# Scores as three float32r products with split operands, and eight row buffers in the first routing

**Profile.** One profiled execution on the slowest core, in us unless ns is written; L12 is line 12 of the kernel. 1 busy time (PEld: TensorE's weight loads), 2 busy tenths in 40 slices (PEclk: granted clock), 3 DMA queues, 4 the chain that ended last, 5 costly groups with the idle time before them and its releaser, 6 DMA issues.

```text
span 2540.0 us, 44118 instructions
## 1 busy us (share of the span) xinstructions
PE 2310.2 (91%) x15008; PEld 1473.2 (58%) x15008; DVE 1634.5 (64%) x3172; ACT 1435.4 (57%) x3465; POOL 1357.5 (53%) x1302
## 2 busy tenths in 40 slices
PE   3499579999999999999999999999999999997797
PEld 3467445665656565656655565565655555554575
DVE  6534246667676767676777776777777767665343
ACT  3322146666666666666666676666666666664221
POOL 5735445546464646564646565656564646453344
PEclk9999879999999999999999999999999999998898
DMA  7354211111111111111111111111111111110432
GB/s 229 113 180 155 69 54 51 42 52 52 52 51 53 52 51 51 51 51 51 51 51 51 53 57 55 47 55 47 55 47 55 46 55 47 51 47 30 134 121 70
DMA packets 101906, 170.30 MB, mean 67 GB/s; under 512 B 17360, under 2 KB 40272, under 8 KB 101392
## 3 DMA queue, kind: packets, MB, share of 16 engines
q1 hardware_dynamic: 91472, 144.59, 17.7%
q0 software_dynamic: 10240, 23.22, 2.6%
HBM read 36.38 MB, written 47.48 MB: 33 GB/s over the span
## 4 chain that ended last, share of the span: by engine, by line
PE 85%; ACT 3%; issue 3%; DVE 3%; DMA 2%; POOL 2%; SPq 1%; POOLq 0%; DVEq 0%; ACTq 0%
PE ps L842 19%; PE ps L855 19%; PE ps L870 19%; PE ps L831 6%; PE ps L762 6%; PE ps L775 6%; PE ps L891 4%; PE ps L883 2%; POOL slot_rows L429 1%; ACT xh L548 1%; PE ps L723 1%; DVE arena L1203 1%; ACT xa L540 1%; PE ps L750 1%; DMA slot_rows<-zeros 1%
## 5 line engine op out<-in xcount | busy, mean ns | idle before, releaser
L597 ACT ACTIVATE probs<-ps,negmax 128x512 f32<-128x512 f32 x1024 | 696.6, 688 | 309.2 <-DVE negmax L1196 308.8
L1196 DVE TENSOR_REDUCE negmax<-ps 128x2 f32<-128x1024 f32 x512 | 625.3, 1221 | 107.8 <-PE ps L842 95.6
L451 POOL TENSOR_TENSOR qk<-rope_t,rope 128x512 f32<-128x512 f32 x256 | 327.9, 1281 | 628.5 <-ACT rope_t L590 628.5
L1203 DVE COPY arena<-ps 128x512 f32<-128x512 f32 x512 | 351.9, 687 | 425.9 <-PE ps L855 425.9
L842 PE MATMUL ps<-qk 64*128 64x512 f32 x2048 | 585.4, 649 | 8.0 <-POOL qk L459 8.0
L855 PEld LDWEIGHTS ps<-ident,probs 128*128 128x128 f32 x4096 | 455.5, 142 | 221.6 <-issue 198.8
L855 PE MATMUL ps<-ident,probs 128*128 128x128 f32 x4096 | 551.4, 278 | 32.9 <-issue 31.4
L870 PE MATMUL ps<-arena,ckv 128*64 128x256 f32 x4096 | 498.8, 385 | 5.0 <-ACT arena L605 4.0
L870 PEld LDWEIGHTS ps<-arena,ckv 128*64 128x64 f32 x4096 | 271.6, 137 | 314.3 <-issue 185.2
L455 POOL TENSOR_TENSOR rope_t<-rope_t,rope 128x512 f32<-128x512 f32 x256 | 327.4, 1279 | 166.3 <-DMA rope_t<-rope_t 166.3
L605 ACT COPY arena<-ps 128x512 f32<-128x512 f32 x512 | 300.1, 586 | 174.8 <-PE ps L855 174.8
(11 more groups left out here) (114 smaller groups left out, 2061.3 us busy)
## 6 DMA issues: line engine op xcount, KB each, us to landing
rope_t<-rope_t SPq DMA_DIRECT2D x512, 128.0 KB, 2.0
stack<-parts SPq DMA_DIRECT2D x64, 256.0 KB, 4.3
slot_rows<-zeros SPq DMA_DIRECT2D x8, 1290.0 KB, 8.3
arena<-slot_rows SPq DMA_DIRECT2D x16, 516.0 KB, 5.3
slot_rows<-zeros SPq DMA_DIRECT2D x1, 5200.0 KB, 18.5
arena<-slot_rows SPq DMA_DIRECT2D x16, 260.0 KB, 4.7
expert_rows<-zeros SPq DMA_DIRECT2D x16, 256.0 KB
w1s<-in_w SPq DMA_DIRECT2D x16, 256.0 KB, 4.1
```

Of the source, the lines that this page charges most:

```text
L451: nc.gpsimd.tensor_tensor(qk[:, par, z, :], rope_t[:, z, :], rope[:, 2 * z, :], ALU.mult).then_inc(a_cos, 1)
L597: act.activation(probs[:, v % 2 * 2 + h, :], ps[:, S_BANK + v % 2 * 2 + h, :], ACT.Exp, bias=negmax[:, v % 2, h:h + 1], accum_out=den[:, p ...
L1196: nc.vector.tensor_reduce(negmax[:, v % 2, :], ps[:, S_BANK + v % 2 * 2:S_BANK + v % 2 * 2 + 2, :], AX, ALU.max, negate=True).then_inc(a_m ...
L1203: nc.vector.tensor_copy(pT[:, par, 1, :, v * P:(v + 1) * P], ps[:, T_BANK + 1, :].rearrange("p (c q) -> p c q", c=GT)).then_inc(a_pTb, 1)
```

**Starting point.**

| What | Before |
|---|---|
| median of three runs | 2539.68 us |
| profiled execution, its time and its span | 2541.8 us, 2540.0 us |
| PE busy | 2310.2 us (91%) |
| DVE busy | 1634.5 us (64%) |
| ACT busy | 1435.4 us (57%) |
| POOL busy | 1357.5 us (53%) |
| PE's share of the chain that ended last | 85% |
| L842 (scores), 2048 instructions, mean | 649 ns |
| POOL's first rotation pass, steps from 1227.32 to 1319.79 us | 6 steps in 92.47 us |

**Computes.**

```python
x = x + 0.5 * ffn(layernorm(x))          # first stage
x = x + attn(layernorm(x))               # attention stage
x = x + 0.5 * ffn(layernorm(x))          # last stage

def ffn(h):                              # T = 8192 tokens, E = 8 experts, top 1
    logits = x @ gate_w.T + gate_b
    idx, top_prob = argmax(softmax(logits)), max(softmax(logits))
    pos = running count of each expert's tokens; keep = pos < capacity   # capacity 1280
    buf[idx, pos] = x where keep
    out = (relu(buf @ w1 + b1) @ w2 + b2)[idx, pos] * top_prob * keep

def attn(x):                             # 16 heads of 64
    h = layernorm(x) * ln_scale + ln_bias
    c_q, c_kv = h @ w_down_q.T, h @ w_down_kv.T
    q, k, v = rope(c_q @ w_up_q.T), rope(c_kv @ w_up_k.T), c_kv @ w_up_v.T
    attn = softmax(q @ k.T / 8)
    return (attn @ v) @ w_out.T + x
```

**Patch.** Rotated q and k are now split: a high part rounded to float32r (q by VectorE, k by ScalarE), and a low part, the rest, by POOL. A score group is three float32r products that add up in PSUM, high by high, high by low and low by high, each for both heads. POOL's order in a rotation is two cosine products, then sine product and sum of q, of k, then the two low parts; scores wait for the low parts. The last steps of routing in the attention stage (`slots`) go from VectorE to POOL, and the scatters move to other steps. In the first stage there are eight row buffers in place of four, the four new ones in memory that is free then. The small constants are loaded behind the first quarter of x, the slots are zeroed four rows to a piece, and the loops of the first stage and of the experts are unrolled.

```diff
+RING = 8
...
-        qk = sb("qk", [P, 2, 2, SEQ])
+        qk = sb("qk", [P, 2, SEQ])
+        qh = sb("qh", [P, 2, 2, SEQ], F32R)
+        ql = sb("ql", [P, 2, 2, SEQ], F32R)
...
-        hid = [rope_t, qk[:, :, :, :].rearrange("p a b s -> p (a b) s")]
+        hid = [rope_t, probs[:, :, :]]
+        ring = [stage[:, k, :, 0:RESID] for k in range(RB)] + [
+            arena[:, 0, HEADS * LAT + k * GT * RESID:HEADS * LAT + (k + 1) * GT * RESID].rearrange(
+                "p (t w) -> p t w", w=RESID) for k in range(RING - RB)]
...
+        def stage_end(eng, k, drained=False):
+
+            if drained:
+                eng.sem_inc(s_stage, 1)
+            else:
+                eng.drain().then_inc(s_stage, 1)
...
-            for dst, src in early:
-                sp.dma_start(dst, src).then_inc(s_early, 16)
+                if q == 0:
+                    for dst, src in early:
+                        sp.dma_start(dst, src).then_inc(s_early, 16)
...
-            zero(ffn[0].slots[0:SLOTS, :], 2, SLOTS, s_zeroed[0])
+            zero(ffn[0].slots[0:SLOTS, :], 4, SLOTS, s_zeroed[0])
...
-                with sp.Fori(0, EXP // 2) as i:
+                for i in range(EXP // 2):
...
+            def slots(n, buf):
+
+                f, group, g = ffn[1], slice(n * GT, (n + 1) * GT), nc.gpsimd
+
+                def then(ins):
+                    ins.then_inc(f.slot, 1)
+                    done[0] += 1
+                    pool.wait_ge(f.slot, n * 5 + done[0])
+
+                done = [0]
+                pool.wait_ge(f.place, n * 4 + 4)
+                g.tensor_scalar(kept[:, :], place1[:, :], float(CAP + 1), None, ALU.is_lt)
+                then(g.tensor_tensor(slot[:, :], place1[:, :], base[:, :], ALU.add))
+                then(g.tensor_scalar(slot[:, :], slot[:, :], -1.0, None, ALU.add))
+                g.tensor_tensor(inv[:, :], kept[:, :], inv[:, :], ALU.mult)
+                then(g.tensor_tensor(away[:, :], slot[:, :], spare[:, group], ALU.subtract))
+                g.tensor_scalar(stage[:, buf, :, WEIGHT], inv[:, :], 0.5, None, ALU.mult)
+                then(g.tensor_tensor(away[:, :], away[:, :], kept[:, :], ALU.mult))
+                then(g.tensor_tensor(away[:, :], away[:, :], spare[:, group], ALU.add))
+                g.tensor_copy(sidx[:, buf, :], away[:, :]).then_inc(f.routed, 1)
...
             def rotate(n, par):
 
-                for z in range(2):
+                g = nc.gpsimd
+
+                def cos(z):
                     pool.wait_ge(a_raw, n * 2 + (z + 1))
-                    nc.gpsimd.tensor_tensor(qk[:, par, z, :], rope_t[:, z, :], rope[:, 2 * z, :],
-                                            ALU.mult).then_inc(a_cos, 1)
+                    if n >= 1:
+
+                        pool.wait_ge(a_low, n * 2 + z - 1)
+                    g.tensor_tensor(qk[:, z, :], rope_t[:, z, :], rope[:, 2 * z, :], ALU.mult).then_inc(a_cos, 1)
+
+                def add(z):
 
                     pool.wait_ge(a_swap[z], n * 32 + 32)
-                    nc.gpsimd.tensor_tensor(rope_t[:, 2 + z, :], rope_t[:, 2 + z, :], rope[:, 2 * z + 1, :],
-                                            ALU.mult).then_inc(a_sin, 1)
+                    g.tensor_tensor(rope_t[:, 2 + z, :], rope_t[:, 2 + z, :], rope[:, 2 * z + 1, :],
+                                    ALU.mult).then_inc(a_sin, 1)
                     pool.wait_ge(a_cos, n * 2 + (z + 1))
                     pool.wait_ge(a_sin, n * 2 + (z + 1))
-                    nc.gpsimd.tensor_tensor(qk[:, par, z, :], qk[:, par, z, :], rope_t[:, 2 + z, :],
-                                            ALU.add).then_inc(a_qk, 1)
+                    g.tensor_tensor(qk[:, z, :], qk[:, z, :], rope_t[:, 2 + z, :], ALU.add).then_inc(a_sum, 1)
+
+                def low(z):
+
+                    pool.wait_ge(a_high[z], n + 1)
+                    g.tensor_tensor(ql[:, par, z, :], qk[:, z, :], qh[:, par, z, :].bitcast(F32), ALU.subtract
+                                    ).then_inc(a_low, 1)
+
+                cos(0)
+                cos(1)
+                add(0)
+                add(1)
+                low(0)
+                low(1)
...
-            with pool.Fori(0, GROUPS // RB) as i:
-                for u in range(RB):
-                    scatter(f, i * RB + u, u)
+            for n in range(GROUPS):
+                scatter(f, n, n % RING)
...
-                if c == 1 and b > 1:
-                    scatter(f, b - 2, b % 2 * 2)
+                if c == 0 and b > 1:
+                    slots(b - 2, b % 2 * 2)
+                if c in (4, 5) and b > 1:
+                    scatter(f, b - 2, b % 2 * 2, range(c % 4 * 2, c % 4 * 2 + 2))
...
+            def high(n):
+
+                if n >= 2:
+                    act.wait_ge(a_s, n * 4 - 4)
+                act.wait_ge(a_sum, n * 2 + 2)
+                act.copy(qh[:, n % 2, 1, :], qk[:, 1, :]).then_inc(a_high[1], 1)
...
+                if n + 1 < STEPS:
+                    high(n + 1)
...
+            for n in range(GROUPS):
                 if n >= 2:
                     exps_of_logits(f, n - 2)
-                rows(n, n)
+                if n % (GROUPS // XQ) == 0:
+                    act.wait_ge(f.rs, n // (GROUPS // XQ) + 1)
+                if n >= RING:
+
+                    act.wait_ge(f.scat[n % RING], 16 * GT * (n // RING))
+                rows(n, n % RING)
...
-                    pe.wait_ge(a_qk, n * 2 + 2)
-
-                for h in range(2):
-                    r = h * DH
-                    last = pe.matmul(ps[:, S_BANK + v % 2 * 2 + h, :], qk[r:r + DH, par, 0, v * P:(v + 1) * P],
-                                     qk[r:r + DH, par, 1, :], start=True, stop=True)
+                    pe.wait_ge(a_low, n * 2 + 2)
+
+                for k, (left, right) in enumerate(((qh, qh), (qh, ql), (ql, qh))):
+                    for h in range(2):
+                        r = h * DH
+                        last = pe.matmul(ps[:, S_BANK + v % 2 * 2 + h, :], left[r:r + DH, par, 0, v * P:(v + 1) * P],
+                                         right[r:r + DH, par, 1, :], start=(k == 0), stop=(k == 2))
...
+            def high(n):
+
+                if n >= 2:
+                    dve.wait_ge(a_s, n * 4 - 4)
+                dve.wait_ge(a_sum, n * 2 + 1)
+                nc.vector.tensor_copy(qh[:, n % 2, 0, :], qk[:, 0, :]).then_inc(a_high[0], 1)
...
-                if c == 1 and b > 1:
-                    slots(f, b - 2, b % 2 * 2)
...
+                if n + 1 < STEPS:
+                    high(n + 1)
...
```

More of the change, by code:

```diff
@@ L112, in macaron_kernel @@
         top, first, total, inv, place1, kept, base, slot, away = (sb(f"route{n}", [P, GT]) for n in range(9))
-        sidx = sb("sidx", [P, RB, GT], U32)
+        sidx = sb("sidx", [P, RING, GT], U32)
         vac = sb("vac", [P, XT])
@@ L116, in macaron_kernel @@
         oidx = sb("oidx", [P, 2, XT], U32)
-        zeros = sb("zeros", [P, 2 * RW])
+        zeros = sb("zeros", [P, 4 * RESID])
         stage = sb("stage", [P, RB, GT, RW])
@@ L187, in __init__ @@
                 self.routed = s("routed")
-                self.scat = [s(f"scat{k}") for k in range(RB)]
+                self.slot = s("slot")
+                self.scat = [s(f"scat{k}") for k in range(RING if r == 0 else RB)]
                 self.w1 = [s("w1_0"), s("w1_1")]
@@ L229, in macaron_kernel @@
         a_sin = sem("a_sin")
-        a_qk = sem("a_qk")
+        a_sum = sem("a_sum")
+        a_high = [sem("a_high0"), sem("a_high1")]
+        a_low = sem("a_low")
         a_s = sem("a_s")
@@ L257, in alone @@
             eng.sem_inc(s_alone, 1)
-        def stage_end(eng, k):
-            eng.drain().then_inc(s_stage, 1)
+        def stage_end(eng, k, drained=False):
[3 more added lines that the diff above has]
+                eng.drain().then_inc(s_stage, 1)
             eng.wait_ge(s_stage, N_STAGE * k)
@@ L328, in _ @@
             sp.wait_ge(s_wvo_mm, PAIRS)
-            ffn_dma(ffn[0], [(par, GROUPS // RB) for par in range(RB)], ffn[1])
+            ffn_dma(ffn[0], [(par, GROUPS // RING) for par in range(RING)], ffn[1])
             def load_y(n):
@@ L419, in l_rsqrt, with scatter @@
                 g.tensor_tensor(shift2[:, :], ratio[:, :], shift[:, 1, :], ALU.mult).then_inc(l_rs, 1)
-            def scatter(f, n, par):
+            def scatter(f, n, par, tiles=range(GT)):
                 if f.width == RW:
@@ L427, in scatter @@
                     alone(pool)
-                for j in range(GT):
+                for j in tiles:
                     nc.gpsimd.indirect_dma_start(
                         f.slots, bass.IndirectOffsetOnAxis(ap=sidx[:, par, j:j + 1], axis=0),
-                        stage[:, par, j, 0:f.width], None).then_inc(f.scat[par], 16)
+                        (ring[par] if f.width == RESID else stage[:, par])[:, j, 0:f.width], None
+                        ).then_inc(f.scat[par], 16)
             def store_rows(f):
```

(69 more changed lines are left out.)

**Effect.** The edit saved 3.8% of the run time.

The kernel now takes 2443.99 us (median of 4 runs, 2442.31 to 2444.12) beside 2540.76 us of the kernel before on the same chip: ratio 0.9616, 95% interval 0.9599 to 0.9632, 97 us less. The profiled execution has a span of 2442.3 us.

A forecast was written before the change was run, and what follows sets the result against it. The prediction took the attention stage to be bound by TensorE, busy 91% of the span and 85% of the chain that ended last. It summed 2540 - 72 (attention) - 12 (first stage) = 2456 us, range 2420 to 2530.

The forecast's parts named there:

- The kernel ends at 2456 us, 84 us faster.: Whole kernel: 2540 us less 72 in the attention stage and 12 in the first; faster by over 0.2% with chance 0.86.
- all 72 us of the attention stage: Attention stage: 107 us from shorter score groups, less 35 us taken back by POOL's passes and copies of high parts.
- average step of 15.4 us: Attention stage: mean length of a step, with 128 steps, TensorE busy 91% of the span.
- A score group gives back 0.21 us, 107 us in all.: Attention scores: three overlapping float32r products take about 0.85 us, not 1.06; 512 groups give a ceiling of 107 us.
- the rival of 2860 us: Attention scores: float32r products of two heads don't overlap, 1.71 us per group, 333 us added; slower in all had 0.11.
- POOL's longer chain lets scores start again after 13.8 us, and takes back 35 us.: Attention steps: about 9.1 us of POOL passes follow the second raw copy before scores; 0.27 us per step is lost.
- The first stage gives 12 us.: First stage: eight buffers free little over 7.4 us of slot waits; earlier constants, cheaper zeroing and unrolled loops make it 12.

**Why the prediction was right in its total and wrong in its parts.**

**The main cause.** The change takes 97 us off. Nearly half of it, 42 to 47 us, comes from a side edit: the last routing steps of the attention stage, seven VectorE instructions of 128x4 in each of 14 batch rows, no longer run beside POOL's rotation passes. With that edit alone the kernel took 2498.1 us in place of 2543.0; with the edit undone in the changed kernel it took 2488.2 us in place of 2444.0. With the same instructions kept on VectorE, but placed where POOL has no pass, the kernel before took 2495.6 us. Started during a POOL pass such an instruction took 0.9 to 1.3 us in place of 0.15 and ended when the pass ended; in the row looked at closely the chain took 5.0 us in place of 1.1, and the copy that TensorE needs stood behind it. TensorE then idled 2.5 to 2.9 us in 11 of the 14 rows, and behind nine of its 13 waits there its granted clock was 0.50 for a while (1.2 GHz in place of 2.4). With the same idle time of 2.55 us a step took 18.7 us where the clock fell and 17.1 where it did not; nine times 1.6 us, an estimate from these steps, is 14 of the 46 us that the attention stage lost when the steps moved.

What the trace shows there is a wait for the end of the other engine's instruction, and not a slower one. By the Trainium skill, SBUF — State Buffer, section "SBUF: two separate sides", the port pair that both engines use is "an exclusive lock, not a bandwidth split": whoever starts first keeps it for the whole instruction. The instructions that were held here have two SBUF inputs, against a POOL pass that reads SBUF, or are a scalar operation or a cast from SBUF to SBUF, which the same page's section "Who interferes with whom" counts among those that can take the pair. By that rule the trace agrees (0.92 to 1.28 us beside 0.15, each ending within 0.03 us of a pass).

The second part is the products. With one float32 product in their place, all copies and POOL passes kept, the kernel took 2489.5 us, 43 us more. Their net gain is smaller, as the copies and passes cost something too: from ScalarE's first copy of q in the attention stage to its last copy of k the kernel with only the routing steps moved took 1926.9 us and the changed one 1888.8, 38 us less. The third part is the first stage and the way into attention, 12.9 us by the timelines. Along this line 46 + 38 + 13 is 97 us. Taken in the other order, with the products first, the same stretch gives the routing steps 50 us and the products 34 (1972.9, 1938.8 and 1888.8 us, the middle one in one of the two longer executions).

**"The kernel ends at 2456 us, 84 us faster."** Measured 2444.0 us, 97 us faster, inside the forecast range of 2420 to 2530. But the sum gave all 72 us of the attention stage to the products and nothing to the moved routing steps. That step failed. The products gave 38, and the edit priced at nothing gave 46: two misses of opposite sign, and that they nearly cancel is luck. The evidence lay in the trace before: a distance between steps of 18.7 us where its neighbours have 14.5. The prediction worked from an average step of 15.4 us, which hides it.

**"A score group gives back 0.21 us, 107 us in all."** Measured 0.16 us (0.90 in place of 1.06), 82 us. The size was off: 0.285 us per float32r product of 512 columns was taken from a pair of such products of 128 rows; in the groups the products of both heads start 0.34, 0.23 and 0.32 us apart, 0.89 in all. That the heads overlap was right: the rival of 2860 us, six products one after the other, did not happen.

**"POOL's longer chain lets scores start again after 13.8 us, and takes back 35 us."** The mechanism was right, the size a little low. The second raw copy, ScalarE's copy of unrotated k, ended 4.61 us after the step's first scores (4.57 forecast). From there to the end of the low parts it took 10.0 us in the light step shown, not 9.1, so that scores started after 14.7 us (the forecast's own terms add up to 13.7, not 13.8). POOL stood 0.36 us for the high part of q, which VectorE has in its order behind three other jobs though its input was ready 2.4 us before, and the two low passes took 2.95 us beside a VectorE sum of two SBUF tiles, 2.5 in the steps without it. Without the low passes the kernel took 2425.6 us, so this wait costs 19 us. Of the 82 us that the shorter groups freed, 38 reached the end and 44 were lost; 35 were forecast, all put down to POOL and the high copies. The wait for POOL is less than half of it. Most of the rest is in two of a row's eight steps, which carry preparation and routing and whose length (15.8 and 15.0 us) stayed at what it was before even when the low passes were gone. There TensorE, without the low passes, waited longer for ScalarE than before the change: 8.8 us in all for a PSUM bank, where there was no such wait, and 9.8 in place of 3.7 us for the copied probabilities. No run shortened those waits, nor took the high copies apart from them, so this part is read from the traces and not shown by a run.

**"The first stage gives 12 us."** It gave 12.9 us up to the first raw copy. Eight buffers account for 4 to 5 of them: with four buffers the kernel took 2449.0 us in place of 2444.0, and the experts began 4.3 us later. The constants, zeroing and unrolled loops of the routing brought 3.0 us together. Some 5 us came where attention begins, where the change also drops a drain of POOL; the prediction did not name it, and no run shows it alone. So the total of this part came out near, but some of it from an edit that its sum did not hold.

**What to carry to other kernels.**

Before the cost of a change is worked out from an average step, list the distances between steps one by one: a few long ones point to a stall that any edit may remove or bring back. Small VectorE instructions between SBUF tiles belong in the gaps of POOL's large passes, or on POOL itself; when an instruction of 128x4 shows 1.1 us, look at what POOL is doing at its end. Price a stall of TensorE with what follows it: here a wait of 2.55 us made a step 2.6 us longer, or 4.2 where the granted clock fell behind it. And when one engine's work gets shorter, ask in each kind of step what it will wait for next: here 44 of 82 us were lost, 19 to POOL's chain and most of the rest in steps where TensorE waits for ScalarE.

**What was unexpected of the hardware.**

- A VectorE instruction of 128x4 from SBUF to SBUF took 0.92 to 1.28 us when it was caught by a POOL pass of 1.27 us, and 0.15 to 0.17 us in a gap or at a pass's very end (50 and 48 of 98). Where the chain falls among POOL's passes decides how many are held: one to four of the seven, and in the row with one there was no long step at all.
- The wait that this gave TensorE is put down to "issue" in the view of waits (29.4 us in 12 waits from 400 to 2200 us), not to VectorE.
- Behind nine of 13 such waits, of 1.9 to 2.9 us, TensorE's granted clock was 0.50, behind three others of 2.5 us and one of 0.9 it stayed at 1.00. In the kernels without these waits it stayed at 1.00 in all steps of that stage from 400 to 2180 us.
- Three float32r products of two heads took 0.90 us, one float32 product of the same two 1.06 us: 0.16 us less, where 0.21 had been estimated.
